# FP4 feed-forward with its loops written out, two steps of the quantizer on ScalarE, and another order of the chains

### What does this kernel compute?

```python
def fp4_quant_dequant(x):                       # blocks of 16 in the last dimension
    xb = x.reshape(shape[:-1] + (shape[-1] // BLOCK, BLOCK))
    scale = jnp.maximum(jnp.max(jnp.abs(xb), axis=-1, keepdims=True) / 6.0, 1e-12)
    idx = jnp.searchsorted(_MID, jnp.abs(xb / scale))
    return (_GRID[idx] * jnp.sign(xb / scale) * scale).reshape(shape)   # 0 .5 1 1.5 2 3 4 6

gate, y = fp4_linear(x, w_gate), fp4_linear(x, w_up)     # 128 -> 352; fp4_linear quantizes both sides
return fp4_linear(jax.nn.silu(gate) * y, w_down)         # 352 -> 128
```

### What was edited?

All eight chunks are written out in the program of each engine, without hardware loops. The instruction that took the maximum of the exponent and 1 and multiplied by `HALF_STEP` leaves VectorE; ScalarE computes `Relu(HALF_STEP * e - HALF_STEP)` in its place, and VectorE adds the missing `HALF_STEP` within the following addition and subtraction. The small product of `inv` with `TIES_DOWN` goes into the product with the rows. So a quantizing is cut into a part before the Relu (5 instructions) and one after it, and the parts of two chunks are interleaved; the normalized rows are quantized two chunks ahead, with two buffers each. GpSimd scales back chunk c-1 after it has multiplied chunk c+1, in place in `h_u`. TensorE transposes the normalized rows of chunk c+2 after the down products of chunk c-1. The diff, cut (`layer_norm`, `copy_z`, `gates`, `copy_hidden`, `turn_z`, `gate_up` and `add` keep their work):

```diff
                     @block.scalar
-                        layer_norm(0, 0)
-                        layer_norm(1, 1)
-                        copy_z(0, 0)
-                        gates(0, 0)
-                        copy_z(1, 1)
-                        def step(c, s):
-                            if is_chunk(c + 2):
-                                layer_norm(c + 2, s)
-                            if is_chunk(c + 1):
-                                gates(c + 1, 1 - s)
-                            copy_hidden(c, s)
-                            if is_chunk(c + 2):
-                                copy_z(c + 2, s)
-                        chunk_steps(act, step, 1, NC - 3)
+                        def offset_z(c):
+                            act.wait_ge(z_begun, (c + 1) * CUT)
+                            nc.scalar.activation(z_e[:, c % 2, :], z_e[:, c % 2, :], ACT.Relu, bias=minus_half_step[:, 0:1],
+                                                 scale=HALF_STEP).then_inc(z_offset, 1)
+                        def offset_h(c):
+                            act.wait_ge(h_begun, (c + 1) * CUT)
+                            nc.scalar.activation(h_e[:], h_e[:], ACT.Relu, bias=minus_half_step[:, 0:1],
+                                                 scale=HALF_STEP).then_inc(h_offset, 1)
+                        layer_norm(0)
+                        layer_norm(1)
+                        offset_z(0)
+                        offset_z(1)
+                        copy_z(0)
+                        layer_norm(2)
+                        gates(0)
+                        copy_z(1)
+                        for c in range(NC):
+                            if c + 1 < NC:
+                                gates(c + 1)
+                            if c + 2 < NC:
+                                offset_z(c + 2)
+                            if c + 3 < NC:
+                                layer_norm(c + 3)
+                            if c:
+                                copy_hidden(c - 1)
+                            offset_h(c)
+                            if c + 2 < NC:
+                                copy_z(c + 2)
+                        copy_hidden(NC - 1)
                     @block.vector
+                        def scaled(chain, x, u, e, amax, inv, n):
...
+                            chain(nc.vector.scalar_tensor_tensor(u.rearrange("p (n k) -> p n k", k=FB), blocks, TIES_DOWN,
+                                                                 inv.unsqueeze(2).to_broadcast([P, n, FB]),
+                                                                 ALU.mult, ALU.mult))
+                            chain(nc.vector.tensor_scalar(e.bitcast(U32), u.bitcast(U32), EXPONENT, None, ALU.bitwise_and))
+                        def rounded(chain, u, e):
+                            chain(nc.vector.scalar_tensor_tensor(u, e, HALF_STEP, u, ALU.add, ALU.add))
+                            chain(nc.vector.scalar_tensor_tensor(u, u, -HALF_STEP, e, ALU.add, ALU.subtract))
...
+                        begin_z(0)
+                        begin_z(1)
+                        end_z(0)
+                        end_z(1)
+                        for c in range(NC):
+                            if c + 2 < NC:
+                                begin_z(c + 2)
+                            begin_h(c)
+                            if c + 2 < NC:
+                                end_z(c + 2)
+                            end_h(c)
+                            if c:
+                                add(c - 1)
+                        add(NC - 1)
                     @block.gpsimd
+                        hidden(0)
+                        for c in range(NC):
+                            if c + 1 < NC:
+                                hidden(c + 1)
+                            if c:
+                                scale_back(c - 1)
+                        scale_back(NC - 1)
                     @block.tensor
+                        turn_z(0)
+                        gate_up(0)
+                        turn_z(1)
+                        for c in range(NC):
+                            if c + 1 < NC:
+                                gate_up(c + 1)
+                            if c:
+                                down(c - 1)
+                            if c + 2 < NC:
+                                turn_z(c + 2)
+                        down(NC - 1)
```

More of the change, by code:

```diff
@@ L122, in build @@
         minus_half = sb("minus_half", [P, NT])
+        minus_half_step = sb("minus_half_step", [P, 1])
         rstd = sb("rstd", [P, NT])
@@ L177, in _ @@
                                  t["x"][b].rearrange("(t p) d -> p t d", p=P)).then_inc(loaded, 16)
-                sp.wait_ge(iota_done, 5)
+                sp.wait_ge(iota_done, 6)
                 sp.dma_start(ones_dram, ones_row[:]).then_inc(loaded, 16)
@@ L188, in _ @@
                 nc.gpsimd.memset(ones_row[:], 1.0).then_inc(iota_done, 1)
-                pool.wait_ge(iota_done, 5)
+                nc.gpsimd.memset(minus_half_step[:], -HALF_STEP).then_inc(iota_done, 1)
+                pool.wait_ge(iota_done, 6)
                 nc.gpsimd.affine_select(out=ident[:], in_=ident[:], compare_op=ALU.not_equal, fill=1.0, base=0,
@@ L372, in build, with wait @@
         NC = NT // CT
[L374 to L387, removed]
+        def wait(e, s, value):
+            if value > 0:
+                e.wait_ge(s, value)
         def fp4_ffn():
@@ L399, in fp4_ffn @@
                 z_t = lb("z_t", [P, 2, BANK])
[L400 to L403, removed]
+                z_u = lb("z_u", [P, 2, BANK])
+                z_e = lb("z_e", [P, 2, BANK])
+                z_max = lb("z_max", [P, 2, BANK // FB])
+                z_inv = lb("z_inv", [P, 2, BANK // FB])
                 gate = lb("gate", [P, 2, FI])
@@ L412, in fp4_ffn @@
                 normed = sem(ph + "normed")
-                z_chain = sem(ph + "z_chain")
+                z_begun = sem(ph + "z_begun")
+                z_ended = sem(ph + "z_ended")
+                z_offset = sem(ph + "z_offset")
                 z_turned = sem(ph + "z_turned")
@@ L419, in fp4_ffn @@
                 h_mul = sem(ph + "h_mul")
-                h_chain = sem(ph + "h_chain")
+                h_begun = sem(ph + "h_begun")
+                h_ended = sem(ph + "h_ended")
+                h_offset = sem(ph + "h_offset")
                 h_quantized = sem(ph + "h_quantized")
@@ L428, in fp4_ffn @@
                 DOWN = TURNED
-                H_STEPS = STEPS - 1
+                CUT = 5
+                Z_END = 3
+                H_END = 2
                 with nc.Block() as block:
@@ L432, in _, with layer_norm @@
                     def _(act):
-                        def layer_norm(c, s):
-                            hold(act, z_turned, FREE + (c - 1) if not isinstance(c, int) or c > 1 else FREE)
+                        def layer_norm(c):
+                            wait(act, z_turned, c - 1)
                             for k in range(CT):
                                 tile = c * CT + k
-                                nc.scalar.activation(z[:, s, k * D:(k + 1) * D], xs[:, tile, :], ACT.Identity,
-                                                     bias=shift[:, bass.ds(tile, 1)],
-                                                     scale=rstd[:, bass.ds(tile, 1)]).then_inc(normed, 1)
@@ L442, in copy_z @@
[L442 to L449, removed]
+                                nc.scalar.activation(z[:, c % 2, k * D:(k + 1) * D], xs[:, tile, :], ACT.Identity,
+                                                     bias=shift[:, tile:tile + 1],
+                                                     scale=rstd[:, tile:tile + 1]).then_inc(normed, 1)
@@ L450, in gates, with copy_z @@
+                        def copy_z(c):
+                            act.wait_ge(z_turned, c + 1)
+                            wait(act, gu_ready, (c - 1) * CT)
+                            nc.scalar.copy(z_t[:, c % 2, :], bank(0)).then_inc(z_copied, 1)
+                        def gates(c):
                             for k in range(CT):
-                                act.wait_ge(gu_ready, FREE + c * CT + (k + 1))
-                                if not isinstance(c, int) or c * CT + k >= 2:
-                                    act.wait_ge(h_mul, FREE + c * CT + (k - 1))
+                                act.wait_ge(gu_ready, c * CT + (k + 1))
+                                wait(act, h_mul, c * CT + (k - 1))
@@ L456, in gates, with copy_hidden @@
                                 nc.scalar.copy(up[:, k % 2, :], bank(UP + k % 2, FI)).then_inc(up_copied, 1)
[L458 to L461, removed]
+                        def copy_hidden(c):
+                            act.wait_ge(h_turned, c + 1)
+                            wait(act, down_ready, c - 1)
@@ L462, in copy_hidden @@
                             for f in range(NF):
                                 w = min(P, FI - f * P)
```

(114 more changed lines are left out.)

### What does the profiler show before the change?

How to read it: one execution, slowest core, us unless ns; L and a number is a source line. 1 busy time by engine, 2 the same in 40 slices (tenths; PEclk the granted TensorE clock), 3 DMA queues, 4 the chain that set the end, 5 groups by cost and what they waited for, 6 DMA issues and landing times. The chain is left out here.

```text
span 2587.9 us, 34302 instructions
## 1 busy us (share of the span) xinstructions
PE 1893.7 (73%) x10773; PEld 822.0 (32%) x10773; DVE 1666.3 (64%) x2755; ACT 1270.7 (49%) x2627; POOL 485.7 (19%) x606
## 2 busy tenths in 40 slices
PE   2564659999999996665555777547876886788874
PEld 1443302222222221354444422113332333333333
DVE  4995669999999993328953688644553554455523
ACT  1333418888888886233323344314443543444532
POOL 2333310000000000413332466600000000000002
PEclk9776859999999998787865798768888988888986
DMA  1000321011011001000000244462243234224111
GB/s 45 1 0 23 73 51 29 18 32 30 18 30 29 20 18 34 22 0 1 0 1 31 73 145 143 149 161 65 66 105 87 66 83 108 66 66 104 29 44 33
DMA packets 80339, 135.75 MB, mean 52 GB/s; under 512 B 15944, under 2 KB 64990, under 8 KB 72496
## 3 DMA queue, kind: packets, MB, share of 16 engines
q1 hardware_dynamic: 77532, 132.82, 19.6%
q10 hardware_dynamic: 2656, 1.05, 0.2%
HBM read 88.44 MB, written 45.38 MB: 52 GB/s over the span
## 5 line engine op out<-in xcount | busy, mean ns | idle before, releaser
L1316 ACT ACTIVATE p_probs<-banks 128x512 f32<-128x512 f32 (+3 forms) x1792 | 875.7, 554 | 474.4 <-PE banks L1221 376.0
L1221 PE MATMUL banks<-p_q,p_k 51*128 51x512 bf16 (+8 forms) x2560 | 728.5, 362 | 163.4 <-DMA p_q<-rowmax_parts 157.2
L1280 DVE CUSTOM_DVE_ANT_0 p_masked_scores<-banks,p_unmasked 128x896 f32<-128x896 f32 (+7 forms) x512 | 382.2, 758 | 415.2 <-issue 357.1
L1276 DVE TENSOR_REDUCE p_rowmax<-banks 128x1 f32<-128x1024 f32 x512 | 603.3, 1220 | 53.3 <-PE banks L1198 38.5
L1198 PE MATMUL banks<-p_k,p_q 48*128 48x512 bf16 (+4 forms) x1792 | 537.3, 376 | 71.8 <-DMA p_k<-second_k_parts 37.5
L1221 PEld LDWEIGHTS banks<-p_q,p_k 51*128 51x128 bf16 (+2 forms) x2560 | 236.1, 98 | 671.6 <-ACT p_probs L1316 335.0
L1239 PE MATMUL banks<-p_probs,p_v 128*32 128x512 f32 (+3 forms) x3584 | 434.7, 561 | 6.2 <-ACT p_outs L1289 5.4
L1198 PEld LDWEIGHTS banks<-p_k,p_q 48*128 48x128 bf16 (+1 forms) x1792 | 133.0, 98 | 224.8 <-DVE p_rowmax L1276 68.0
L700 POOL TENSOR_TENSOR p_rest<-p_whole,p_parts 128x512 f32<-128x512 f32 x96 | 114.1, 1192 | 160.2 <-ACT p_parts L684 160.2
L684 ACT CAST p_parts<-p_whole 128x512 bf16<-128x512 f32 x96 | 59.3, 618 | 168.0 <-DVE p_whole L672 166.8
L1154 POOL TENSOR_SCALAR p_rowmax<-p_maxes 128x16 f32<-128x16 f32 x32 | 8.1, 254 | 694.5 <-DVE p_maxes L1280 694.5
(11 more groups left out here) (193 smaller groups left out, 2182.6 us busy)
## 6 DMA issues: line engine op xcount, KB each, us to landing
p_k<-second_k_parts SPq DMA_DIRECT2D x64, 320.0 KB
p_q<-second_q_parts SPq DMA_DIRECT2D x16, 960.0 KB
second_k_parts<-p_parts SPq DMA_DIRECT2D x32, 384.0 KB, 2.5
second_q_parts<-p_parts SPq DMA_DIRECT2D x32, 384.0 KB, 2.6
p_q<-second_q_parts SPq DMA_DIRECT2D x16, 640.0 KB
p_k<-second_k_parts SPq DMA_DIRECT2D x16, 640.0 KB
p_q<-second_q_parts SPq DMA_DIRECT2D x16, 320.0 KB
attention_out<-p_outs SPq DMA_DIRECT2D x256, 18.0 KB
```

The costliest lines, as they stand in the source:

```text
L1221: last = nc.tensor.matmul(big[:, score_bank(slot), c0 - half * BANK:BANK], operand(ke, s, c, j, r, kt * P, (kt + 1) * P), operand(qe, s, c ...
L1276: nc.vector.tensor_reduce(rowmax[:, x, at:at + 1], src[:, 0:w], AX.X, ALU.max, negate=True).then_inc(found, FOUND)
L1280: nc.vector.tensor_tensor_reduce(masked_scores[:, find_no(i, n) % FIND_SLOTS, 0:w], src[:, 0:w], unmasked[:, S - w:S], 1.0, NEG, ALU.add, ...
L1316: nc.scalar.activation(probs[:, n % PROBS, heads[u % HG], c0:BANK], big[:, score_bank(slot), c0:BANK], ACT.Exp, scale=scale).then_inc(exp_ ...
```

### How fast was the old version?

| what | us |
|---|---|
| time, median of 3 runs | 2589.91 (2589.61 to 2592.69) |
| the profiled execution's own time | 2589.71 |
| its span in the trace | 2587.9 |
| first feed-forward, first normalizing to last addition (47.18 to 221.23) | 174.05 |
| second feed-forward, the same (1159.00 to 1333.12) | 174.12 |
| VectorE busy in the first of these | 146.61 |
| TensorE busy in it | 101.01 |
| GpSimd busy in it | 59.25 |
| ScalarE busy in it | 56.12 |

### What was predicted before the run?

A second loop through GpSimd, TensorE and the copies, not shortened by relieving VectorE, was taken to bound each stage: 75 us of ends plus five 20.8 us periods, 179 against 174, +9 us for both; 2598 us, range 2578 to 2617.

### Did it help?

Run time went up by 0.89%.

| | before | after |
|---|---|---|
| median, us | 2590.14 (2589.61 to 2592.69, 4 runs) | 2612.94 (2609.57 to 2627.45, 4 runs) |
| ratio, 95% interval | | 1.0089 [1.0050, 1.0128] |
| profiled execution, time and span | 2589.71, 2587.9 | 2627.45, 2625.6 |
| first feed-forward | 174.05 | 189.12 (47.20 to 236.32) |
| second feed-forward | 173.80 (1159.32 to 1333.12) | 187.78 (1178.40 to 1366.18) |

The kernel is slower by 22.8 us in the median. (The second stage of before is counted here from its first normalizing at 1159.32; the table ahead of the prediction began 0.32 us earlier.) The execution that was profiled after is the longest of its four; a fifth, of 2605.18 us, is on record beside them and is not in the median.

The account below looks back on a forecast made before the run.

Parts of the forecast that it names:

- The work taken from VectorE does not shorten the stage: Feed-forward stages: VectorE loses near 2 us a chunk, but a second loop runs in the same time and is not shortened.
- The transposes of the next normalized rows and their copy: TensorE's 1.06 us of transposes and the 0.60 us copy, until now hidden under the hidden copies, come into the loop.
- the wait for VectorE's addition: The second loop's only slack, between scaling back (ends 165.00) and transposes (start 166.56): 1.56 us, taken off the period.
- A chunk will pass every 20.8 us: Each feed-forward stage: 20.52 - 1.56 + 1.06 + 0.60 = 20.62 us a chunk, estimated at 20.8 with VectorE's contention.
- the growth of the instructions on the loop: GpSimd's products (4.86 us) and scaling back (3.03 us) meet VectorE's long hidden instructions; 20.62 us is raised to 20.8.
- At the ends, 11 us earlier and 17 us later: Each stage: third chunk's gates some 11 us earlier by quantizing ahead; last chunk some 17 us more after its gates.
- The sum: 179 us for a stage against 174, 9 us for both: A stage: 75 us of ends and five periods of 20.8 us, 179 us against 174; +9 us for both stages.
- The strongest way to faster: VectorE's idle time shrinks its contention with GpSimd: period 19.3 us, kernel 2583 us; faster was given 0.23.

### Why the direction was right and the size a third of it

The prediction was 2598 us, 8 us over before; 2612.9 us was measured, 22.8 us over (ratio 1.0089 [1.0050, 1.0128]).

The main cause of the measured outcome: in the changed kernel the next chunk's gate products can start only after a chain of gate products, GpSimd's four products, the scaling back of the chunk two behind, transposes, copies, down products and the next rows' transposes, and this chain, not VectorE, sets the period (from a chunk's first Silu to the next chunk's). A chunk's hidden rows were ready to be scaled back at 168.49 us and waited 10.6 us, to 179.07, because GpSimd's program has another chunk's products first; for 4.7 us of that GpSimd was idle. With GpSimd scaling back before it multiplies, and nothing else altered in the changed kernel, it took 2548.4 us (ratio 0.9833 [0.9812, 0.9855]), and a period went from 22.4 to 15.5 us. Against before, the first stage of the profiled execution grew by 15.1 us: 7.4 us in five periods (22.4 us each in place of 20.9) and 7.7 us at its two ends.

Step by step:

- *The work taken from VectorE does not shorten the stage, as VectorE is not the only loop.* Right, and shown: with the maximum and the product back on VectorE (one instruction each for a chunk's normalized and hidden rows) and the order kept, the kernel took 2618.3 us (1.0096, against 1.0089), though VectorE then worked 11.9 us more in the first stage. The same two instructions are worth 13 us where VectorE sets the period: with GpSimd scaling back first, the ratio was 0.9883 with them on VectorE and 0.9833 with the Relus on ScalarE. The Trainium skill, Perfetto Trace Analysis, "Optimizing Scalar/DVE Operations", says that moving some work from a saturated VectorE to ScalarE may make sense; the runs agree under its condition. VectorE was busy 19.59 of 20.52 us of a period before, but 18.21 of 22.69 us in the changed kernel with the two instructions back on it, where moving them gained nothing.
- *The transposes of the next normalized rows and their copy, now behind the down products, enter the loop, and the wait for VectorE's addition leaves it.* Right in kind, wrong in size. The prediction read both from one period: 1.66 us in, 1.56 us out. On the average of the five periods 1.46 us came in, and the wait went from 2.64 to 0.05 us. With these transposes put back ahead of the down products the period was 20.4 us, in a kernel of 2604.0 us (1.0055 [1.0031, 1.0080]).
- *A chunk will pass every 20.8 us.* This is the step that failed: it was 22.4 us on average. The base was off by 0.4 us, as the one period that was read lasted 20.52 us and before's five averaged 20.9. More was lost in the growth of the instructions on the loop, for which 0.2 us was put down. Averages of the five periods, before against after: from the first Silu to the scaling back 5.78 against 6.90 us, the scaling back 2.89 against 3.15, from the start of the down products to what follows them 3.75 against 4.90. Together that is 2.5 us where 0.2 was said. The wait that left was larger than said too (2.6 us), and so the period grew by 1.5 us and not by more. In the first two GpSimd stands behind VectorE's long instructions (a product of 2.01 us beside one, where one takes 0.93 alone). In the last, TensorE is slower: its granted clock over the five periods was 0.73, against 0.76 before, and 0.50 throughout a stretch of down products of 5.29 us, where before's shortest, of 2.78 us, ran at 1.00.
- *At the ends, 11 us earlier and 17 us later.* The lead (from the first normalizing to the third chunk's first Silu) was 9.4 us shorter (44.1 to 34.7) and the end (from the eighth chunk's first Silu to the last addition) 17.0 us longer (25.3 to 42.4). The sum of the ends, 77.1 us against 75 said, was near.
- *The sum: 179 us for a stage against 174, 9 us for both.* The difference is 10 us for both, and the forecast was put 8 us over. The 174 us were measured, with five periods of 104.6 us together, and the prediction set 104 us for the new ones. So a loss that it meant, 0.28 us a period, stood in its sum as a small gain, and the whole of its loss came from the ends (75 us against 69.4).
- *The strongest way to faster: less contention between VectorE and GpSimd and a period of 19.3 us.* It did not come. VectorE's idle time lay beside the transposes, the copies and the down products, where GpSimd had nothing to do; during the scaling back VectorE's instruction stood still as before (2.96 us where 0.69 is its time).

So the direction came out right by the ends alone; that the periods added as much again in the first stage was not in the sum, though the loop that caused it was named.

What fell away: the loops written out are no cost (2593.9 us, 1.0004 [0.9989, 1.0019], with only that done to the kernel before). And GpSimd's order alone was not before's bound: exchanged there, it gave 2587.5 us, beside 2585.9 us without the exchange (1.0005 [0.9992, 1.0017]), and in its trace the transposes still waited for VectorE's addition. So the change did remove one bound, VectorE's chain with the addition behind it, and walked into the next.

What stays open: the profiled execution after was the longest of four, so how the 22.8 us of the median divide between longer periods and longer ends is known for that execution only. With the maximum and the product back on VectorE, a profile at that kernel's median shows periods of 22.0 us in the same order. What the five periods cost was tested by two runs; what the ends cost was not tried by itself. The end was 42.6 us with the two instructions back on VectorE, 38.2 with GpSimd scaling back first, and 32.5 with both, so neither alone explains the 17.0 us. Why the down products ran at a lower clock was not tested either.

### What carries over to other kernels?

Before work is moved off the busiest engine, follow one item once around all engines, in the order in which each engine's own program is written, and add up that loop; where it is as long as the busiest engine's work, the move buys nothing until the loop is cut. Look for the instruction that is ready and waits behind another item's work on an engine that is mostly idle: here one exchange of two steps on GpSimd, busy a third of the stage, was worth 64 us, while the same exchange in the kernel before, where VectorE's addition held the loop as well, was worth nothing. And read the loop from the average of several chunks: the five periods before ran from 19.0 to 24.1 us. Running further ahead moved time from the front of the stage to its end here (9.4 us less, 17.0 us more), and with eight chunks the end counts.

### What did the runs show of the hardware?

VectorE and GpSimd held each other up by whole instructions here, not by shares. A VectorE instruction with two inputs in SBUF that began 0.8 us into a scaling back took 2.96 us and ended 0.55 us behind it (159.79 against 159.24); alone it took 0.69 us. With the scaling back first, a `TENSOR_SCALAR` of 32 columns took 1.35 us in place of 0.18, and ended 0.03 us behind the scaling back. The 1408-column reduction kept its 1.6 us, also beside GpSimd's products. The rows by form, of the first stage of after and, below it, of the changed kernel with GpSimd scaling back before it multiplies (busy us, mean ns):

```profile
L505 DVE SCALAR_TENSOR_TENSOR p_z_u<-p_z_e,p_z_u 128x512 f32<-128x512 f32 x8 | 14.2, 1770 | 1.1 <-ACT p_z_e L442 0.9
...
L496 DVE TENSOR_REDUCE p_h_max<-p_hid 128x88 f32<-128x1408 f32 x8 | 12.9, 1617 | 6.2 <-POOL p_hid L561 6.0
```

```profile
L496 DVE TENSOR_REDUCE p_h_max<-p_hid 128x88 f32<-128x1408 f32 x8 | 12.9, 1617 | 5.6 <-POOL p_hid L561 5.4
...
L497 DVE TENSOR_SCALAR p_z_max<-p_z_max 128x32 f32<-128x32 f32 x8 | 7.9, 988 | 0.3
L499 DVE SCALAR_TENSOR_TENSOR p_z_u<-p_z,p_z_inv 128x512 f32<-128x512 f32 x8 | 7.0, 874 | 0.3
L505 DVE SCALAR_TENSOR_TENSOR p_z_u<-p_z_e,p_z_u 128x512 f32<-128x512 f32 x8 | 6.2, 771 | 1.1 <-ACT p_z_e L442 0.9
```

In the second kernel the order puts the scaling back beside VectorE's addition, reduction and a 32-column instruction, and the two lost less to each other: the scaling back took 2.59 us, against 3.03 and 3.23, and VectorE was busy 119.7 us in the stage, against 127.4. The Trainium skill, SBUF — State Buffer, "Who interferes with whom", says that a VectorE instruction with two SBUF inputs contends with a GpSimd instruction that reads SBUF, that whoever starts first makes the other wait out the whole instruction, and that a reduction on this chip never contends; these rows agree.

An idle TensorE cost twice. In the changed kernel the twelve transposes of the hidden rows took 2.82 us after 6.24 us of idle, at a granted clock of 0.50 (1.2 GHz); with the scaling back first they followed the gate products at once and took 1.47 us, at 1.00 (2.4 GHz). Over such a period the granted clock was 0.70 and 0.89. In the kernel before, too, they took 2.79 us after 6.79 us of idle.
